# The second graph pass by products with a table of edge counts, in a graph and feed-forward kernel on Trainium2

### What does this kernel compute?

```python
src = src[_o]; dst = dst[_o]                       # _o = argsort(dst)
edge_index = jnp.stack([src, dst])
x = x + L0_gnn(layernorm(x), ...)                  # edge filter network, gather by src, sum by dst
x = x + L0_ffn(layernorm(x), ...)
x = x + L1_gnn(layernorm(x), L1_gnn_W, edge_index)
x = x + L1_ffn(layernorm(x), ...)

def L1_gnn(x, W, edge_index):
    loops = jnp.arange(N)
    src = concatenate([edge_index[0], loops]); dst = concatenate([edge_index[1], loops])
    deg = segment_sum(ones_like(src), src)
    vals = rsqrt(deg)[src] * rsqrt(deg)[dst]
    h = x @ W.T
    return segment_sum(vals[:, None] * h[dst], src)
```

### Which lines change?

A DRAM table `count_d` holds, for each pair of nodes (`dst` row, `src` column), the number of edges between them in bf16. During the first pass ScalarE's queue fills it with zeros (49 blocks of 128 rows), VectorE counts equal pairs near each edge (34 turns of 23 columns), and GpSimd scatters the counts as two-byte cells: 301 columns in the first pass and 481 behind it. The node products also keep `h2` on chip as three bf16 parts that add up to it. The second pass then loads the table in 4 groups of up to 13 blocks of `src`, 49 loads of 128 rows in each group, and forms for each block of `src` and each block of `dst` three bf16 products (49 x 49 x 3 = 7,203), which add up in PSUM over the whole group; VectorE adds 49 tiles into `X`. A flag that is read on the chip chooses between this and the old way; with these inputs it is the new one. The serial chain of schedules ahead of the node products goes.

```diff
-    MOVE_FROM, MOVE_TO = FIRST_TURNS + 1, (NT - LSET) // LSET
+    MOVE_FROM, MOVE_TO = 5, (NT - LSET) // LSET
+SHIFT = 13
+LINE = 1 << SHIFT
+GROUPS = ((0, 13), (13, 25), (25, 37), (37, 49))
+    count_d = nc.dram_tensor("count_d", (NPAD, LINE), BF16, kind="Internal").ap()
+    count_cells = count_d.rearrange("d (s e) -> (d s) e", e=1)
+        Ab = W[:, 0:LSET * 832].bitcast(BF16).rearrange("p (a n) -> p a n", a=LSET)
...
 # SyncE, second pass
+                if narrow:
+                    def load_counts(g, k, u):
+                        lo, hi = GROUPS[g]
+                        j, n = u * LSET + k, BLOCKS * g + u * LSET + k
+                        wait(eng, e2["agg"], n - LSET + 1)
+                        eng.dma_start(Ab[:, (k + BLOCKS * g) % LSET, 0:(hi - lo) * P],
+                                      count_d[bass.ds(j * P, P), lo * P:hi * P]).then_inc(s_in2[(k + BLOCKS * g) % LSET], 16)
...
 # GpSimd
-            def scatter_src(place, record, s_done):
-                eng.indirect_dma_start(out=rec_s[:, :], out_offset=bass.IndirectOffsetOnAxis(ap=place, axis=0),
-                                       in_=record, in_offset=None).then_inc(s_done, 16)
+            def scatter_count(cell, many, s_done):
+                eng.indirect_dma_start(out=count_cells[:, :], out_offset=bass.IndirectOffsetOnAxis(ap=cell, axis=0),
+                                       in_=many, in_offset=None).then_inc(s_done, 16)
...
+                if narrow:
+                    return
 # ScalarE, first pass: one block of zeros each 8 supertiles
+            def fill_blank(j):
+                eng.wait_ge(s_blank, j * 16)
+                eng.dma_start(count_d[bass.ds(j * P, P), 0:BLOCKS * P].rearrange("p (k n) -> p k n", k=4),
+                              blank.bitcast(BF16).unsqueeze(1).to_broadcast([P, 4, BLOCKS * P // 4])).then_inc(s_blank, 16)
...
 # ScalarE, node products
+                    eng.activation(flat(H3[0]), bank[4 + a][:, 0:H], ACT.Copy, scale=rs[:, bass.ds(t, 1)])
                     eng.activation(ob[:, a, :], bank[4 + a][:, 0:H], ACT.Copy,
                                    scale=rs[:, bass.ds(t, 1)]).then_inc(p2["out"], 1)
+                if "mid" in do:
...
+                    eng.activation(H3[1][:, bass.ds(t, 1), :].rearrange("p a n -> p (a n)"), rest1[:, a, :],
+                                   ACT.Copy).then_inc(p2["mid"], 1)
 # TensorE, second pass
+                        for i in range(hi - lo):
+                            half, final = i % 2, last and (i % 2 == 1 or i == hi - lo - 1)
+                            if begin and g and half == 0:
+                                before = GROUPS[g - 1]
+                                eng.wait_ge(e2["add"], min(before[0] + i + 2, before[1]))
+                            for n in range(3):
+                                ins = eng.matmul(bank[i // 2][:, half * H:(half + 1) * H], Ab[:, a, i * P:(i + 1) * P],
+                                                 H3[n][:, bass.ds(j, 1), :].rearrange("p a n -> p (a n)"),
+                                                 start=begin and half == 0 and n == 0, stop=final and n == 2)
+                        ins.then_inc(e2["agg"], 1)
...
 # VectorE, first pass (one turn is 8 supertiles; 12 instructions a turn, the widest of 79 x 23)
-                      count=count, fills=((0, FIRST_TURNS, order_first, first_end),
-                                          (FIRST_TURNS, MIDDLE_TURNS, order_middle, middle_end),
-                                          (MIDDLE_TURNS, ORDER_TURNS, order_rest, order_end)))
+                      count=count, fills=((0, 2, None, None), (2, 2 + CUTS, counts, None)) if narrow else ())
+                    eng.tensor_tensor(equal, around, own.unsqueeze(1).to_broadcast([P, 2 * NEAR - 1, CUT]),
+                                      ALU.is_equal).then_inc(s_fill, 1)
...
 # VectorE, node products
-            schedule(chain, 1, 2)
...
-            blocks_of_supertiles()
...
+                if "rest" in do:
...
+                    eng.tensor_tensor(rest1[:, a, :], ob[:, a, :], H3[0][:, bass.ds(t, 1), :].rearrange("p a n -> p (a n)"),
+                                      ALU.subtract).then_inc(p2["rest"], 1)
+                if "low" in do:
...
+                    eng.tensor_tensor(flat(H3[2]), rest1[:, a, :], flat(H3[1]), ALU.subtract).then_inc(s_low, 1)
 # VectorE, second pass
+                    for g, (lo, hi) in enumerate(GROUPS):
+                        eng.wait_ge(e2["agg"], BLOCKS * (g + 1))
+                        for i in range(hi - lo):
+                            v = X[:, lo + i, :]
+                            eng.scalar_tensor_tensor(v, bank[i // 2][:, i % 2 * H:(i % 2 + 1) * H], rs[:, lo + i:lo + i + 1], v,
+                                                     ALU.mult, ALU.add).then_inc(e2["add"], 1)
```

More of the change, by code:

```diff
@@ L60 @@
 EARLY_COUNTS = 10
+SHIFT = 13
+LINE = 1 << SHIFT
+NEAR = 40
+CUT = 23
+SLACK = 100.0
+GROUPS = ((0, 13), (13, 25), (25, 37), (37, 49))
 def wait(eng, sem, value):
@@ L159, in gnn_ffn_kernel @@
         pos_src = col(10592, I32)
[L160 to L167, removed]
+        blank = R[:, 3200:3984]
+        near = R[:, 4400:4400 + CUTS * SPAN].bitcast(I32).rearrange("p (m n) -> p m n", n=SPAN)
+        many_all = R[:, 8192:8192 + SCATTERS // 2].bitcast(BF16)
+        equal = R[:, 8600:8600 + (2 * NEAR - 1) * CUT].rearrange("p (d c) -> p d c", c=CUT)
+        node_of, far_off = R[:, 10420:10420 + SPAN].bitcast(I32), R[:, 10525:10525 + CUT + NEAR]
+        cell_all = R[:, 10592:10592 + SCATTERS].bitcast(I32)
+        over, pair = R[:, 12592:12592 + CUT + NEAR], R[:, 12660:12660 + SPAN].bitcast(I32)
+        ahead_of = R[0:1, 8800:8800 + NT]
+        sooner, later, aside, change = (R[:, 7904 + 24 * k:7904 + 24 * k + CUT] for k in range(4))
+        aside, change = aside.bitcast(I32), change.bitcast(I32)
+        edge_i = R[0:1, 7604:7604 + 2 * NEAR + SCATTERS * P - E].bitcast(I32)
+        H3 = [XT[:, k, :].bitcast(BF16)[:, 0:NPAD * 2].rearrange("p (t n) -> p t n", n=H) for k in range(2)]
+        H3.append(R[:, 0:NPAD].bitcast(BF16).rearrange("p (t n) -> p t n", n=H))
+        Ab = W[:, 0:LSET * 832].bitcast(BF16).rearrange("p (a n) -> p a n", a=LSET)
+        rest1 = W[:, 4096:5120].rearrange("p (a n) -> p a n", a=NSET)
         src_lo, src_hi = col(11392), col(12192, BF16, COLS // 2)
@@ L249, in gnn_ffn_kernel @@
         sidx = sb("sidx", [P, CHUNK], I32)
+        smany = sb("smany", [P, 8], BF16)
+        spare_i = sb("spare_i", [P, CUT], I32)
         srec = sb("srec", [P, CHUNK, 3], I32)
@@ L470, in load1 @@
                        .then_inc(s_ldr[a], 16)
-                steps(eng, load1, ("load", 0), count=count, ahead=LSET, before=stage_begin,
-                      fills=((MOVE_FROM, MIDDLE_TURNS + 2, stage_next, lambda: eng.wait_ge(s_srcpos, 2)),
-                             (MIDDLE_TURNS + 2, MOVE_TO, stage_next, None)))
+                steps(eng, load1, ("load", 0), count=count, ahead=LSET,
+                      fills=((0, 1, pairs_around, None), (1, MOVE_FROM, None, stage_begin),
+                             *((a, b, lambda j, u, ready=ready: stage_next(j, u, ready), None)
+                               for a, b, ready in ((MOVE_FROM, 13, 3), (13, 40, 11), (40, MOVE_TO, 14)))) if narrow else ())
             either(eng, 0, loads1)
@@ L483, in loads2 @@
             def loads2(count, narrow):
+                if narrow:
[5 more added lines that the diff above has]
+                                      count_d[bass.ds(j * P, P), lo * P:hi * P]).then_inc(s_in2[(k + BLOCKS * g) % LSET], 16)
+                    for g in range(len(GROUPS)):
+                        for k in range(LSET):
+                            load_counts(g, k, 0)
+                        with eng.Fori(1, BLOCKS // LSET) as u:
+                            for k in range(LSET):
+                                load_counts(g, k, u)
+                        for k in range(BLOCKS // LSET * LSET, BLOCKS):
+                            load_counts(g, k, 0)
+                    return
+                for v, a in ((dst_i, dst), (src_i, src)):
+                    for part in (slice(0, SPLIT), slice(SPLIT, ROWS)):
+                        eng.dma_start(v[part, :], two(a)[part, :]).then_inc(s_edges, 16)
+                eng.wait_ge(s_order, 4)
                 def load2(k, u, do):
                     q, _, a = at(k, u)
-                    wait(eng, e2["oh"], q - LSET + 1)
+                    wait(eng, e2["oh"], (q - LSET + 1) * 2)
                     wait(eng, e2["agg"], q - LSET + 1)
-                    s = q * SUP if narrow else eng.value_load(offs_i[0:1, bass.ds(q, 1)], min_val=0, max_val=E)
+                    s = eng.value_load(offs_i[0:1, bass.ds(q, 1)], min_val=0, max_val=E)
                     eng.dma_start(erec[:, a, :], rec_s[bass.ds(s, SUP), :].rearrange("(p g) f -> p (g f)", g=GRP))\
-                       .then_inc(s_rec2[a], 16)
```

(169 more changed lines are left out.)

287 lines of the change are left out of this document (118 added, 169 removed).

### Where does the old version spend its time?

One profiled execution on the slowest core, in us unless ns is written; L12 is line 12 of the kernel. 1 busy time (PEld: TensorE's weight loads), 2 busy tenths in 40 slices (PEclk: granted clock), 3 DMA queues, 4 the chain that ended last, 5 costly groups with the idle time before them and its releaser, 6 DMA issues. The chain is left out here.

```text
span 3772.2 us, 77714 instructions
## 1 busy us (share of the span) xinstructions
PE 3278.8 (87%) x18548; PEld 2787.5 (74%) x18548; DVE 2473.6 (66%) x6708; ACT 1579.6 (42%) x3670; POOL 2396.4 (64%) x2440
## 2 busy tenths in 40 slices
PE   5899999999999999985799976777777777729997
PEld 3799999999999999973588854555555555518886
DVE  6699998888888877777322245666666666652444
ACT  6566666666666666635688842000000000023232
POOL 1356777777777777667777776777777777740000
PEclk9999999999999999996899988999999999969999
DMA  5333333333333333301000013333333333300000
GB/s 148 85 84 83 84 84 84 85 84 85 85 85 84 84 86 85 83 10 28 2 1 1 1 32 88 105 105 105 105 105 105 105 105 106 106 19 16 17 19 29
DMA packets 331444, 265.16 MB, mean 70 GB/s; under 512 B 250311, under 2 KB 280068, under 8 KB 331259
## 3 DMA queue, kind: packets, MB, share of 16 engines
q0 software_dynamic: 100816, 207.58, 19.6%
q1 hardware_dynamic: 225172, 52.63, 7.0%
q10 hardware_dynamic: 5396, 4.32, 0.4%
HBM read 241.68 MB, written 21.99 MB: 70 GB/s over the span
## 5 line engine op out<-in xcount | busy, mean ns | idle before, releaser
L594 POOL DMA_INDIRECT W<-h,erec x1564 | 1518.7, 971 | 673.8 <-issue 396.6
L1082 PE MATMUL bank<-W 128*128 128x256 f32 x3128 | 779.7, 392 | 231.5 <-DMA W<-h,erec 228.9
L1082 PEld LDWEIGHTS bank<-W 128*128 128x128 f32 x3128 | 564.2, 190 | 447.0 <-issue 353.5
L949 PE MATMUL bank<-m_sb,W 128*128 128x256 f32 x3128 | 738.1, 379 | 0.0
L949 PEld LDWEIGHTS bank<-m_sb,W 128*128 128x128 f32 x3128 | 593.5, 190 | 76.9
L599 POOL DMA_INDIRECT rec_s<-R x506 | 522.7, 1033 | 154.2 <-issue 154.2
L1656 DVE SCALAR_TENSOR_TENSOR X<-bank,rs,X 128x256 f32 x782 | 342.3, 479 | 360.2 <-PE bank L1082 359.8
L690 ACT ACTIVATE st<-st (+5 forms) x13 | 2.9, 220 | 1087.7 <-DVEq L1218 1087.6
L743 ACT ACTIVATE W<-bank 128x512 f32<-128x512 f32 x391 | 233.5, 597 | 525.2 <-PE bank L949 522.5
L960 PEld LDWEIGHTS bank<-W 128*128 128x128 f32 x3128 | 410.4, 192 | 21.6 <-DVE W L1358 1.5
L936 PE MATMUL bank<-W,m1e 101*128 101x128 f32 x3128 | 415.0, 276 | 0.0
(11 more groups left out here) (299 smaller groups left out, 3923.1 us busy)
## 6 DMA issues: line engine op xcount, KB each, us to landing
W<-h,erec POOLq DMA_INDIRECT x1564
attr<-in_edge_attr SPq DMA_DIRECT2D x390, 50.0 KB, 1.8
h<-W SPq DMA_DIRECT2D x100, 128.0 KB, 1.7
rec_s<-R POOLq DMA_INDIRECT x506, 2.1
erec<-rec_d SPq DMA_DIRECT2D x391, 3.0 KB
erec<-rec_s SPq DMA_DIRECT2D x391, 3.0 KB, 1.8
out_x<-W SPq DMA_DIRECT2D x24, 256.0 KB, 2.1
rec_s<-srec,sidx POOLq DMA_INDIRECT x294, 2.2
```

The lines of the kernel that those rows point to most:

```text
L594: eng.indirect_dma_start(out=Gt[:, a % GSET, g, :], out_offset=None, in_=table[:, :], in_offset=where).then_inc(s_out[a % GSET], 16)
L949: ins = eng.matmul(bank[4 + b][:, g * H:(g + 1) * H], S1[:, b, k, g * P:(g + 1) * P], m2_sb[:, k, :], start=False, stop=(k == 1 and g == G ...
L1082: ins = eng.matmul(bank[b][:, j * H:(j + 1) * H], hot, Gt[:, a % GSET, g, :], start=(g == 0), stop=(g == GRP - 1))
```

### What were the times without the change?

| | |
|---|---|
| median of 3 runs | 3770.18 us (3769.53 to 3772.09) |
| the profiled execution: its time, its span | 3773.85 us, 3772.2 us |
| TensorE busy, weight loads, VectorE, ScalarE, GpSimd | 87%, 74%, 66%, 42%, 64% |
| HBM read, written | 241.68 MB, 21.99 MB |
| chain that ended last: gather of `h2` (`DMA W<-h,erec`) | 13% of the span |
| late record scatters (`L599 POOL rec_s<-R`) | 506, mean 1033 ns, and 154.2 us idle before them |
| TensorE from 100 to 1000 us, from 1000 to 1560 us (first graph pass) | 893.63 us, 560.00 us busy; granted clock 0.99, 1.00 |
| TensorE from 2400 to 3200 us (second graph pass) | 628.72 us busy; granted clock 1.00 |
| bytes moved from 1000 to 1560 us, from 2400 to 3200 us | 85 GB/s, 105 GB/s |

### Faster or slower?

New time over old: 1.4577, so slower.

The changed kernel takes 5495.99 us (median of 4 runs, 5492.44 to 5498.8) against 3769.86 us: a ratio of 1.4577, with a 95% interval of 1.4551 to 1.4602. The profiled execution has a span of 5497.1 us against 3772.2 us, 1724.9 us more.

What follows compares the result with a forecast made beforehand. The prediction took TensorE to bound the second pass, with 7,203 bf16 products at 112 ns (807 us) plus about 30 us. Sum: 3770 - 1005 + 837 = about 3600 us, between 3540 and 3710 us.

Steps and rivals of the forecast that it cites:

- The change takes the gathers, the one-hot tiles and the records away: Second graph pass: these go, GpSimd's 782 gathers being 988 us, and TensorE sets the pace with 7,203 bf16 products.
- strongest way to the other side: Second pass: weight load and computed address make each product 158 ns; pass about 1,165 us, kernel 3930 us; slower overall 0.10.
- What sets the pace of the pass: Second graph pass: TensorE in place of GpSimd, with 7,203 bf16 products of 256 columns, 807 us.
- the old pass and its gap: From node products to the end of the old second pass: about 1,005 us, taken off the 3770 us.
- The price of a product: Second pass, bf16 product of 256 columns on TensorE: 112 ns, between 107 and 158 ns; 807 us in all.
- The pass and the gap ahead of it: New second pass: 837 us, from 807 us of products and about 30 us of turnovers, first load and last additions.
- The 30 us for the changes of group, the first load and the last additions: New second pass: four changes of group, the first load and the last additions add about 30 us to the products.
- The stages ahead: Ahead of the second pass little moves; no more than 10 us expected in the first pass.
- The schedule chain that goes: Ahead of the node products: the schedule chain of 21 us is removed.
- the longer node products: Node products: two more instructions a tile on ScalarE and on VectorE give some 30 us back.
- TensorE was already busy throughout: First pass: TensorE already busy, zeros add about 50 GB/s to 85; no more than 10 us expected.

### Why was the prediction wrong?

**The main cause.** The changed kernel has two ways through the second graph pass and a flag that it works out from the edges on the chip. With these inputs the flag is 0, and the kernel takes the old way: it has built the table of counts for nothing, and only then, with TensorE and ScalarE all but idle, sorts the edges (231 us) and scatters 800 columns of records (1340 us), work that the kernel before had done beside other stages. Of the 1725 us lost, 1554 lie between the node products and the pass, 133 in the pass itself, which walks 440 supertiles of one block in place of 391 of two, and 39 ahead of it. The flag falls by one accident: filler entry 0 ahead of the edge list carries node 0, as does the edge 40 places behind it, and that is read as a node with too many edges. Moving the fillers' node numbers up by one, and nothing else, gave 3599.4 us; letting that term of the flag pass, with the fillers untouched, 3598.96 us; letting the flag's other new term pass, 5496.55 us. With the kernel before sent to its own general path, whose records were already sorted, the time was 3911 us; so it is the late sort that makes the wrong branch so dear.

**The step that failed.** The forecast of 3600 us, against 5496 us measured, took it as given that the new branch runs ("The change takes the gathers, the one-hot tiles and the records away"), and even the description of the change said so without having counted the flag's terms. Its strongest way to the other side was a product of 158 ns, with 3930 us; that the flag could be 0 was not among the ways, and its price, a sort that is no longer hidden, was not worked out: it measured 1554 us between the node products and the pass, where the sum had no term. The whole diff, longer than the extract shown, had all that was needed: a scatter to `rec_s` still stood in it, now behind the node products, and the fillers' numbers could be held against the first edges.

**What held, on the branch that was meant.** With the filler moved, 3599.4 us were measured where 3600 were forecast. What sets the pace of the pass was right (TensorE was busy 736.8 us of the 740 between 2360 and 3100 us), but that the sum came out so near is luck: the new pass took 32 us less than forecast, and the stages ahead of it 38 us more (the old pass and its gap, which the sum takes off at 1005 us, had been 1012 us).

- The price of a product was put at 112 ns (807 us for 7,203) from a bf16 product of 50 columns (31 ns) and the 2.4 GHz clock; 110.2 ns were measured, with the turnover of groups in them. The Trainium skill, in "TensorE: Matmul & The Clock Gate", section Back-to-back issue gap, gives columns / 2.4 + 2.5 ns at the full clock for a product by itself, by which 256 columns would be an estimated 109 ns. For a stream of weight loads and products the same section of the Trainium skill has measured figures instead, 81 ns at 128 columns and 131 ns at 512. This case has such a stream, and its 110.2 ns at 256 columns agree with the formula for the product by itself.
- The pass and the gap ahead of it were put at 837 us and took 804.5 us (2335.7 to 3140.2 us). The 30 us for the changes of group, the first load and the last additions are nearly twice what these took: TensorE waited 8.9 us for the first load of the table, about 3 us in three changes of group together, and the last additions took 4.8 us.
- The stages ahead were forecast to move little, with at most 10 us in the first pass. Its last gather ended at 1638.9 us in place of 1603.6 us, 35 us later, and the node products at 2335.7 us in place of 2297.7 us. The schedule chain that goes (21 us) and the longer node products (84 us in place of 65) did cancel, about as forecast; the first pass did not stay as it was. "TensorE was already busy throughout" was the weak premise: it was busy 300.00 us of the 300 between 1000 and 1300 us, so it had no idle time in which a delay could vanish, and with the filler moved it formed 3% fewer products in that time (1,998 records in place of 2,063).
- The writing of zeros to the table was not the main reason. Doubling it raised the bytes moved from 129 to 180 GB/s and left the first pass as long (1639.2 us). VectorE's counting of equal pairs fits most of the 35 us in time, but no run took it away, and some 5 us are lost before it begins, so the cause stays open. The Trainium skill, in "DMA: Bandwidth & Descriptors", section Issuing engines are not separate DMA queues, says that transfers started by ScalarE, SyncE or GpSimd run on the same 16 DMA engines and interleave. The trace agrees in so far as the added zeros show in the mean share of these 16 (0.56 to 0.61 in place of 0.45 to 0.49) and cost the first pass nothing.

### What carries over to other kernels?

When a change puts a fast path behind a flag that the chip works out, first evaluate the flag on the actual data, fillers and borders included, and price the slow path as the change leaves it, not as it was; here it was 1585 us dearer than the general path of before (5496 against 3911 us), because its preparation had lost its cover. A sentinel must be unable to match a real entry in every comparison that it takes part in, not only in the one that it was made for. In the trace, a branch shows at once in the names and counts of the groups: the tensor that a branch alone reads is there or not.

### What did the runs show of the hardware?

The general form of the second graph pass, which the changed kernel fell back to, walks 440 supertiles of 256 edges with one-hot tiles one block wide, and forms two float32 products for each. In it the granted clock of TensorE stayed low, in the kernel before (held to that form) as in the changed one. The lines below give the window and its length in us, then the busy time and count of TensorE's products, of its weight loads, of VectorE, ScalarE and GpSimd, the granted clock, the DMA share and the GB/s moved. The kernel before held to that form:

```profile
2700.00:2900.00 200.00, 149.62 (x321) 86.78 (x320) 84.28 (x320) 0.00 (x0) 151.28 (x161) 0.60 0.39 106
```

And of the changed kernel:

```profile
4300.00:4500.00 200.00, 148.19 (x321) 85.75 (x321) 84.02 (x318) 0.00 (x0) 151.26 (x161) 0.61 0.39 106
```

And the pass of the kernel before in its own form, with four float32 products a turn:

```profile
2400.00:3200.00 800.00, 628.72 (x2529) 454.24 (x2528) 500.01 (x1580) 0.00 (x0) 607.38 (x633) 1.00 0.39 105
```

With four products a turn TensorE was busy 79% of the time at a granted clock of 1.00, the level of 2.4 GHz. With two it was busy 73% of the time at 0.55 to 0.63, so mostly the lower level of 1.2 GHz, over the 1,127 us of the pass; its idle times between turns were 0.3 to 0.7 us in the timeline of the changed kernel from 4000 to 4020 us. A record took 148.19 / 321 = 462 ns there in place of 628.72 / 2529 = 249 ns, so half the products kept the engine busy nearly as long. GpSimd still set the pace: 880 gathers at 1.25 us are 1100 of the 1127 us, so the low clock cost at most some 27 us here.
